# Narrow attentions: the causal masks and their identity in float32r instead of bf16, cast once on ScalarE

### Which function is being tuned?

```python
scores = jnp.einsum('bhqd,bhkd->bhqk', q, k) * scale
causal = jnp.tril(jnp.ones((S, S), dtype=bool))
scores = jnp.where(causal, scores, jnp.finfo(scores.dtype).min)
attn = jax.nn.softmax(scores, axis=-1)
out = jnp.einsum('bhqk,bhkd->bhqd', attn, v)
```

### Which lines change?

The identity and the two masks are held in float32r. They are loaded as float32 into a new buffer and cast by three ScalarE copies at the start of each narrow stage, and TensorE starts after the third copy. The mask value becomes -2^100. The bf16 mask of the wide attention takes the new value and keeps its type.

```diff
--- before.py
+++ after.py
@@ -28,7 +28,7 @@
 KC = D // P
 TT = CH // P
 QB = S // P
-NEG = -1.0e30
+NEG = -2.0 ** 100
 
 
 PAIRS = [(0, 0), (0, 1), (1, 0)]
@@ -843,9 +843,10 @@
         vp = st.sb("vp", [P, 2, QB, HG, 32])
         pT = st.sb("pT", [P, NBUF, HS, RT, HALF])
         ident = st.sb("ident", [P, P])
-        identh = st.sb("identh", [P, RT, P], BF16)
-        maskh = st.sb("maskh", [P, RT, P], BF16)
-        maskTh = st.sb("maskTh", [P, RT, P], BF16)
+        identh = st.sb("identh", [P, RT, P], F32R)
+        maskh = st.sb("maskh", [P, RT, P], F32R)
+        maskTh = st.sb("maskTh", [P, RT, P], F32R)
+        masks_in = st.sb("masks_in", [P, 3, RT, P])
         pm = st.sb("pm", [P, HS, RT, QB, 2])
         nm = st.sb("nm", [P, HS, RT, QB])
         nb = st.sb("nb", [P, 2, RT, NR, HS, QB], F32R)
@@ -858,6 +859,7 @@
         ST = [st.ps(f"ST{k}") for k in range(3)]
         OT = st.ps("OT")
         consts_in = st.sem("consts_in")
+        masks_cut = st.sem("masks_cut")
         qk_loaded = [st.sem(f"qk_loaded{u}") for u in range(NU)]
         v_loaded = [st.sem(f"v_loaded{u}") for u in range(2)]
         m_stored = st.sem("m_stored")
@@ -1025,8 +1027,8 @@
                 sp.wait_ge(ones_high, u + 1)
                 load_qk(0, u)
                 if u == 0:
-                    for t, key in ((ident, "ident"), (identh, "identh"), (maskh, "maskh"), (maskTh, "maskTh")):
-                        sp.dma_start(t[:], consts[key]).then_inc(consts_in, 16)
+                    for t, key in ((ident[:], "ident"), (masks_in[:, 0], "identh"), (masks_in[:, 1], "maskh"), (masks_in[:, 2], "maskTh")):
+                        sp.dma_start(t, consts[key]).then_inc(consts_in, 16)
                 if u == 1:
                     load_v(0, 0)
                     load_v(0, 1)
@@ -1064,7 +1066,7 @@
         @block.tensor
         def _(pe):
             pe.sem_inc(av_ready, AHEAD)
-            pe.wait_ge(consts_in, 64)
+            pe.wait_ge(masks_cut, 3)
 
             def piece(i, u, p, q):
                 qb, lo, hi, ss = pieces[p]
@@ -1177,6 +1179,9 @@
         def _(act):
             act.sem_inc(e_ready, HELD)
             act.sem_inc(ot_copied, 1)
+            act.wait_ge(consts_in, 64)
+            for k, t in enumerate((identh, maskh, maskTh)):
+                act.copy(t[:], masks_in[:, k]).then_inc(masks_cut, 1)
 
             def exps(i, u, s):
                 n = i * NU + u
@@ -2328,9 +2333,9 @@
     c = {"ident": eye, "identb": eye.astype(bf), "ones": ones, "tri": np.triu(ones),
          "mask": (np.triu(ones, 1) * NEG).astype(bf), 
          "iota": np.tile(np.arange(8, dtype=np.float32), (P, 1))}
-    c["identh"] = np.zeros((P, RT, P), np.float32).astype(bf)
-    c["maskTh"] = np.zeros((P, RT, P), np.float32).astype(bf)
-    c["maskh"] = np.zeros((P, RT, P), np.float32).astype(bf)
+    c["identh"] = np.zeros((P, RT, P), np.float32)
+    c["maskTh"] = np.zeros((P, RT, P), np.float32)
+    c["maskh"] = np.zeros((P, RT, P), np.float32)
     for p in range(P):
         for h in range(RT):
             c["identh"][p, h, h * RH + p % RH] = 1.0
```

### What does the profiler show before the change?

How to read it: one execution, slowest core, us unless ns; L and a number is a source line. 1 busy time by engine, 2 the same in 40 slices (tenths; PEclk the granted TensorE clock), 3 DMA queues, 4 the chain that set the end, 5 groups by cost and what they waited for, 6 DMA issues and landing times. The chain is left out here.

```text
span 4542.9 us, 70825 instructions
## 1 busy us (share of the span) xinstructions
PE 3562.1 (78%) x24296; PEld 2573.0 (57%) x24296; DVE 2117.6 (47%) x3418; ACT 1706.3 (38%) x3328; POOL 534.8 (12%) x388
## 2 busy tenths in 40 slices
PE   5798957688887545668888838935997999997978
PEld 4687845344343444544444325634666888887867
DVE  3233246567663641456666400025775666664211
ACT  3323323156555212325556502112223454443321
POOL 0011213100000000000000030020442111111210
PEclk9899978699988776878999859967999999999999
DMA  5321156644440134893444043345333222221145
GB/s 188 109 73 50 46 201 217 116 59 63 59 59 21 58 61 136 275 199 46 67 59 62 16 146 107 116 156 204 132 127 118 63 81 81 81 63 55 42 127 151
DMA packets 435906, 464.14 MB, mean 102 GB/s; under 512 B 99677, under 2 KB 352032, under 8 KB 434096
## 3 DMA queue, kind: packets, MB, share of 16 engines
q1 hardware_dynamic: 432624, 453.50, 36.9%
q0 software_dynamic: 3072, 7.83, 0.5%
HBM read 265.65 MB, written 196.13 MB: 102 GB/s over the span
## 5 line engine op out<-in xcount | busy, mean ns | idle before, releaser
L1226 DVE TENSOR_REDUCE a_pm<-a_SC 128x2 f32<-128x1024 f32 (+3 forms) x640 | 695.1, 1116 | 395.2 <-PE a_SC L1078 237.7
L1188 ACT ACTIVATE a_pT<-a_ST 128x512 f32<-128x512 f32 (+2 forms) x1280 | 642.0, 555 | 486.5 <-PE a_ST L1116 303.9
L1108 PE MATMUL a_ST<-a_qs,a_ks 50*128 50x512 f32 (+3 forms) x1536 | 334.9, 438 | 124.6 <-ACT a_pT L1188 94.7
L1078 PE MATMUL a_SC<-a_ks,a_qs 48*128 48x512 f32 (+3 forms) x1536 | 352.6, 464 | 89.9 <-DMA a_maskTh<-in_maskTh 51.9
L682 PE MATMUL a_O<-a_v,a_pT 128*128 128x128 f32 (+1 forms) x2816 | 414.6, 294 | 0.0
L725 ACT ACTIVATE a_prob<-a_SC,a_nmax 128x1024 f32<-128x1024 f32 (+7 forms) x288 | 225.7, 784 | 487.4 <-DVE a_nmax L767 455.4
L413 PE MATMUL p_Q<-p_x,p_w 128*128 128x512 f32 x1152 | 335.1, 436 | 88.4 <-DVE p_w L517 72.8
L1130 PE MATMUL a_OT<-a_pT,a_vp 128*32 128x512 f32 (+3 forms) x3072 | 365.6, 551 | 26.4 <-ACT a_osb L1193 20.7
L682 PEld LDWEIGHTS a_O<-a_v,a_pT 128*128 128x128 f32 x2816 | 372.6, 192 | 11.5
L656 PE MATMUL a_SC<-a_kp,a_qp 128*128 128x512 f32 (+2 forms) x1344 | 346.1, 389 | 29.2 <-DVE a_kp L800 22.8
L1078 PEld LDWEIGHTS a_SC<-a_ks,a_qs 48*128 48x128 f32 x1536 | 160.1, 205 | 357.7 <-DVE a_pm L1226 170.1
(11 more groups left out here) (215 smaller groups left out, 5190.9 us busy)
## 6 DMA issues: line engine op xcount, KB each, us to landing
a_qs<-q_parts SPq DMA_DIRECT2D x192, 128.0 KB, 7.0
a_ks<-k_parts SPq DMA_DIRECT2D x192, 128.0 KB, 7.5
q<-p_fin SPq DMA_DIRECT2D x80, 256.0 KB, 2.0
xnT<-n_xnT SPq DMA_DIRECT2D x32, 512.0 KB, 2.8
p_xT<-xnT SPq DMA_DIRECT2D x32, 512.0 KB, 5.3
n_g<-g SPq DMA_DIRECT2D x32, 512.0 KB, 6.6
q_parts<-p_part SPq DMA_DIRECT2D x32, 512.0 KB, 2.8
k_parts<-p_part SPq DMA_DIRECT2D x32, 512.0 KB, 3.4
```

Source lines behind the costliest of these rows:

```text
L1078: last = pe.matmul(bank_of(q)[:, t, x * w:(x + 1) * w], qs[rows, u, s, qb * P:(qb + 1) * P], ks[rows, u, s, lo:hi], start=True, stop=not o ...
L1108: last = pe.matmul(ST[m % len(ST)][:, x * w:(x + 1) * w], ks[rows, u, ss[x], kb * P:(kb + 1) * P], qs[rows, u, ss[x], lo:lo + w], start=Tr ...
L1188: act.activation(dst, src, ACT.Exp).then_inc(e_ready, 1)
L1226: dve.tensor_reduce(dst, src, AX, ALU.max).then_inc(sc_used, 1)
```

### How long did it take before?

| | us |
|---|---|
| Time, median of 3 runs (lowest to highest) | 4556.44 (4544.04 to 4556.69) |
| Profiled execution, its own time | 4544.67 |
| Its span | 4542.9 |
| TensorE matmul busy (24296 instructions) | 3562.1 (78%) |
| VectorE busy | 2117.6 (47%) |
| ScalarE busy | 1706.3 (38%) |
| First and last start of a transposed-mask matmul (both stages) | 885.0 and 2617.5 |
| Idle time of TensorE ahead of `piece` matmuls until the mask's load landed, both stages | 51.9 |
| ScalarE exponential of up to 128x512, mean of one | 0.555 |

### Faster or slower?

Run time went up by 3.5%.

| | before | after |
|---|---|---|
| Time, median (us) | 4556.56 | 4727.79 |
| Lowest to highest | 4544.04 to 4562.38 | 4714.65 to 4793.63 |
| Ratio, 95% interval | | 1.0348 (1.0282 to 1.0414) |
| Span of the profiled execution | 4542.9 | 4791.8 |
| Mean granted clock over the span | 0.884 | 0.832 |

The kernel became 171 us slower by these medians. The profile of after therefore shows more of the effect than the medians do.

What follows compares the result with a forecast made beforehand. The prediction took TensorE to set the pace where the change acts. To the time before, 4556.56 us, it added 45 to 50 us of mask-group delays and some 2 us per stage, predicting 4605 us, range 4535 to 4660.

Steps and rivals of the forecast that it cites:

- The direct cost: Narrow-stage mask groups: longer weight loads add 0.055 us each, 0.11 behind 128 columns; 45 to 50 us after waits.
- The start of the stages: Before TensorE's first matmul in each narrow stage: three casts and twice the mask bytes add some 2 us per stage.
- The rival: Scores behind masks: one type throughout gives back 0.08 us, about 4530 us; chance of faster by over 0.3% 0.2.
- the sum: Over 1024 mask groups: 768 x 0.055 + 256 x 0.11 = 70 us if all exposed, counted as 45 to 50.

### Why was the prediction wrong?

**The main cause.** The change made the kernel 171 us slower by the medians (4727.79 against 4556.56) because TensorE, which sets the pace in the two narrow attention stages, spent far more time there at its half clock. Each stage has 16 units of four heads. In the profiled execution, the longest, 26 of the 32 units spent 611 us at the 1.2 GHz level instead of 92, and that costs 192 of the 223 us that these units grew by; the longer weight loads themselves cost 32. The four shorter executions, with a median 159 us over before, agree: by their mean clocks they spent 1397 us of the whole span at half clock against 1090, which costs 114 us, beside 39 us of loads (1.2 us in each of 32 units) and 3 us at the start of the stages.

**The direct cost came out near the forecast.** The prediction took the weight load to grow from 96 to 190 ns, a mask group (the four mask matmuls of one diagonal block) to grow by 0.055 us, or 0.11 us behind scores of 128 columns, and 45 to 50 us of that to be left after waits. Measured: loads of 188 ns, groups 0.05 us longer (0.14 instead of 0.09), 0.10 us behind 128 columns (0.19 instead of 0.09), and 39 us over all units. The Trainium skill's page "TensorE: Matmul & The Clock Gate", section "Weight-path perf modes", has the fast weight load on only for 128 weight columns of a type other than FP32. The traces agree for bf16, with 96 ns at 128 columns and 135 ns at 127, and float32r, with 188 ns at 128 columns, behaves as a type without the fast load.

**The start of the stages was small, as forecast.** The prediction gave 2 us per stage to casts and larger loads. The three casts take 0.4 us each. From the issue of a stage's first load to its first matmul it takes 18.9 us in the first stage, 16.4 before, and 17.3 us in the second, 16.7 before: 3 us in all.

**The rival was wrong.** The prediction's strongest way to another end said that scores behind masks lose 0.08 us to a switch between bf16 and float32r weights, and that one type gives it back. With one type they still last 0.14 us against 0.15, at full clock.

**The step that failed** is the sum. The prediction read a clock of 0.94 in the first narrow stage before, and then added up the delays of the mask groups as if that clock were given: a change of the clock had no term. It fell to 0.70 and 0.77 in the two stages of the profiled execution, and that was the larger part of the loss in every execution. Against a forecast of 45 to 50 us of delays, 4 us of starts and nothing for the clock, the four shorter executions showed 39, 3 and 114 us. The trace before had shown that it could: TensorE fell to half clock around 1264 us and went on for some 20 us with matmuls in flight for 19.87 of 21 us. The windows view of the kernel before, of that stretch:

```profile
1264.00:1285.00 21.00, 19.87 (x111) 8.11 (x111) 10.01 (x15) 7.97 (x15) 0.00 (x0) 0.52 0.12 20
```

**What the runs settle.** With the masks' moving operand widened to 128 columns everywhere and the loads left as they are, TensorE has more to do and a unit at full clock is 0.4 us longer, and yet the kernel took 4657.99 us, 70 us under the median of after and 57 under that of its four shorter executions. Its time at half clock over the whole span fell from 1397 to 1204 us on average. That makes the clock a cause with a price of its own, not a remainder. With bf16 masks split into more matmuls with more loads, and no float32r in them, the 26 units spent 792 us at half clock and the kernel took 4858.72 us: float32r is not needed for the loss. With float32r on the query-major masks alone it took 4574.49 us (+15), on the transposed masks alone 4661.93 us (+106): it matters where the longer loads stand. With bf16 weights of 127 columns, whose loads take 135 ns, it took 4563.98 us, within the noise.

**What stays open.** Why a delay of 0.05 us per mask group suffices to hold the half clock for up to 137 us on end was not found. It is not the added length alone: the split bf16 masks and the wide float32r masks both bring a unit at full clock to 35.1 us (for the split ones an estimate from its stretches at either level), and the 26 units of the one spent 792 us at half clock and those of the other 237. What part the loads, the number of matmuls and the columns each have was not separated. Float32r weights of 64 columns in half of the mask matmuls left a unit at full clock at 34.7 us: mask groups behind narrow scores became shorter and the transposed groups longer. The kernel took 4779.56 us with still more time at half clock (1592 us over the span), and why is open.

### What carries over to other kernels?

Where TensorE sets the pace and its clock already dips, cost a change twice: once at full clock, from the steps between matmuls, and once for what it may do to the clock, with the price of a unit at half clock beside it (here 55.2 against 34.7 us). Such a price is no rare tail: of the seven changed kernels measured here, five paid it. A 32-fold repeated unit and a marker like the per-unit copy on GpSimd let direct cost and clock be told apart in one trace: compare the shortest units, after a look at whether their clock is 1.00, then the mean clock. In the split run the shortest unit stood at 0.85, and its 39.5 us would have passed for a direct cost over three times too large. For small mask matmuls, weigh the type by the weight load, not by the columns.

### What did the runs show of the hardware?

- Half clock in a busy engine. In after TensorE stayed at the 1.2 GHz level for 110 us in which matmuls were in flight for 107.69 us. The Trainium skill, page "TensorE: Matmul & The Clock Gate", section "Why this matters for your kernels", advises to keep TensorE continuously busy to reach full clock; by these rows busy matmul records alone did not bring it back.
- More work can be faster: 64 more zero columns in half of the mask matmuls took 70 us off the median (4727.79 to 4657.99 us; 57 us without the longest execution).
- Half clock is not half speed for the kernel: a unit took 55.2 us at 1.2 GHz and 34.7 us at 2.4 GHz, 1.6 times as long.
- One weight column less costs 39 ns: bf16 loads of 127 columns take 135 ns, of 128 columns 96 ns, and that was hidden here (4563.98 against 4559.82 us before).
- Small delays cost by where they stand: the same edit on the query-major side costs 15 us and leaves the clock alone, on the transposed side it costs 106 us, most of it clock.
